# A decoder of two layers on one core: the first layer's expert results combined inside the program of the joined attentions

## The chip, the cores and the metric

The kernel runs on one core of one Trainium2 chip. The time is that of one execution on the device, in microseconds. Before the change the median of three timed runs is 2208.41 us (2206.13 to 2208.58). Engines: TensorE (PE, its weight loads PEld), VectorE (DVE), ScalarE (ACT), GpSimd (POOL) and SyncE (SP); each runs its own queue of instructions in order, and waits on semaphores that the others raise.

## The reference

B = 8 batches of S = 256 tokens with D = 256 features pass two layers; each layer is a first mixer, a cross attention over ctx and a layer of experts, with a residual sum and a normalisation behind each:

```python
x = layernorm(x + L0_attn(x))            # convolution by FFT, gates
x = layernorm(x + L0_xattn(x, ctx, ctx)) # causal cross attention, 16 heads
x = layernorm(x + L0_ffn(x))             # best 2 of 8 experts, softmax weights
x = layernorm(x + L1_attn(x))            # self attention, 16 heads of 16
x = layernorm(x + L1_xattn(x, ctx, ctx)) # per query the best 32 of 256 scores only
x = layernorm(x + L1_ffn(x))             # best 2 of 8 experts
```

Each expert layer picks two experts for a token and adds their two outputs, each times its weight, to x.

## The kernel before

decoder() issues one program (a Block) after another: spectrum, mixer, cross attention, then for layer 0 the four parts of experts(): logit_phase, place_phase, expert_phase and combine_phase; then paired_attention, which is layer 1's self and cross attention in one program, and experts() again. At the end of each program all engines meet at a barrier, and Core.clear (lines 57 to 60) clears its semaphores and meets again.

x stays in SBUF for the whole run, in x_all, 16 tiles of 128 tokens. expert_phase writes the routed outputs to ys in DRAM, the first choices of all tokens ahead of the second choices. combine_phase (line 2435 on) takes them back: ScalarE's queue loads a batch's two sets of rows into one of two halves of k_rows (line 2455), VectorE adds the first set times its weight to x (line 2479) and the second set (line 2485), takes statistics and moments (lines 133 and 138), GpSimd makes 1/sqrt of the variance (lines 144 and 147), and VectorE scales into x_all (line 154). Batches go in pairs so that one batch's deviation is made while the other is summed. For layer 1 the same code also adds x and stores the result.

paired_attention (line 1047) works batch by batch. body(i) interleaves, in 16 units u, the cross attention of batch i with the self attention of batch i + 1 and the scores of batch i + 2; names that begin with s_ are of the self attention, with c_ of the cross attention. Counts of a batch are in steps of 16 (STEP), half of one m in 8 (HALF). The order is written out by hand on each engine. In each unit VectorE makes one selection: select(i, u), line 1887, four rounds of max and match_replace over two heads (lines 1898 and 1902). It needs the scores that ScalarE copied (copy_scores, line 1756), and the drop of two units before. ScalarE then makes two exponentials with GpSimd's difference (keep, drop, subtract, lines 1765, 1773, 1234).

Ahead of body(0) stands a prologue in each engine's queue. Its steps, in the order of the data:

- GpSimd s_take(j): copy of x_all into s_xb (line 1169); TensorE s_turn_x transposes it into j_bank (line 1298); ScalarE s_take copies it to s_xT (line 1667).
- TensorE s_qk(j, m), s_v(j) project queries and keys, and values, into j_bank (lines 1313, 1316, 1332); ScalarE copies them (1685 to 1703). All of these, the turned rows and the bias use the one bank j_bank.
- s_score (line 1350) fills four banks with raw scores, VectorE s_maximum reduces them (line 1883), GpSimd split_maxima cuts the maxima in three bf16 pieces (lines 1183 to 1193), TensorE turn_maxima turns them (1357), ScalarE maxima copies them (1716), mirror makes the scores again, transposed and with the maxima subtracted (1366, 1371), ScalarE exponentials (1722), s_gather the products with the values (1383).
- s_turn_raw, s_token_rows (1395, 1738) bring them to token rows in s_tokens; GpSimd s_normalize (1197, 1201) divides, s_residual adds x, the norm follows, and c_take (1175) makes the input of the cross attention; c_turn_x, c_qk and c_score (1413) lead to copy_scores and the first selection.
- turn_bias and project_bias (1463, 1471) make the constant bias from the value bias, VectorE adds bo (1918).

ScalarE's queue begins with the loads of both attentions' weights (ws.load, wc.load, line 2550). SyncE loads a batch of ctx, and then starts six 1 MB loads of layer 1's second expert weights into w_down (prefetch). s_xT, s_val and other tiles of the attention are pieces of w_up and w_down (Carve), whose experts of layer 0 are no longer needed.

Of the kernel before, what the change touches and what calls it, by code (L numbers as in the profile page):

```python
# [22 lines left out]
ALU = mybir.AluOpType  # L23
# [3 lines left out]
P = 128  # L27
B, S, D = 8, 256, 256
N = B * S
# [80 lines left out]
class Norm:  # L110


    def __init__(self, core, tag):
        self.y = core.sb(f"{tag}_y", [P, QT, D])
# [932 lines left out]
def paired_attention(nc, a, g, ws, wc, here, there, beyond, prefetch):  # L1047
# [33 lines left out]
    with ExitStack() as stack:  # L1081
# [16 lines left out]
        s_norm = Norm(core, "s1")  # L1098
        c_probT = there.take(4 * 2 * QT * P).rearrange("p (n h k c) -> p n h k c", n=4, h=2, k=QT)
# [47 lines left out]
        with nc.Block() as block:  # L1147

            @block.sync
            def _(sp):  # L1150
# [5 lines left out]

                load(0)
                sp.wait_ge(ws.loaded, ws.loads)
# [7 lines left out]
            def _(pool):  # L1166
# [70 lines left out]
                s_take(0)  # L1237
                nc.gpsimd.memset(pieces[:, :, :], 0.0).then_inc(filled, 1)
                nc.gpsimd.memset(s_val[:, :, :], 1.0).then_inc(filled, 1)
                nc.gpsimd.memset(c_val[:, :, :], 1.0).then_inc(filled, 1)  # L1240
                s_take(STEP)
                pool.wait_ge(filled, 3)
                split_maxima(0, 0)
                split_maxima(0, 1)
                s_normalize(0, 0)
# [3 lines left out]
                c_take(0)  # L1249
                split_maxima(STEP, 0)  # L1250
                split_maxima(STEP, 1)
                pool.wait_ge(bias_ready, 1)

                def body(i, later, following, third):
                    n = i + STEP
                    for u in range(UNITS):
# [6 lines left out]
                        if u == 1 and later:  # L1263
                            c_normalize(i - STEP, 0)
                        if u == 4 and following:
                            s_normalize(n, 0)
# [27 lines left out]
            def _(pe):  # L1294
# [206 lines left out]
                pe.wait_ge(s_token_ready, STEP)  # L1501
                s_qk(STEP, 0)
# [5 lines left out]
                s_qk(STEP, 1)  # L1508
                pe.wait_ge(wc.loaded, wc.loads)
                pe.wait_ge(s_qk_ready, 2 * STEP)  # L1510
                turn_bias()
                s_score(STEP, 1, 0, s_max_ready, STEP + PAIRS)
                project_bias()
                s_score(STEP, 1, 1, s_max_ready, STEP + HALF)
                pe.wait_ge(bias_ready, 1)
                c_turn_x(0)
                c_qk(0, 0)
                c_score(0, 0, 0, s_max_ready, STEP + HALF + PAIRS)
                c_qk(0, 1)
                pe.wait_ge(c_qk_ready, STEP)  # L1520
                turn_maxima(STEP, 0)
                pe.wait_ge(maxT_ready, STEP + HALF)

                def body(i, later, following, third):
                    n = i + STEP
                    for u in range(UNITS):

                        if following:
                            if u == 0:
                                mirror(n, 0, 0, c_s_read, i)  # L1530
                            if u == 1:
                                mirror(n, 0, 1, s_exp_ready, n)
                            if u == 2:
                                c_score(i, 0, 1, s_exp_ready, n + PAIRS)
                            if u == 3:
# [1238 lines left out]
```

## Time and profile before

| what | value |
|---|---|
| median of three runs | 2208.41 us |
| the profiled execution | 2214.14 us |
| its span | 2212.3 us |
| PE busy | 1578.1 us, 71% |
| DVE busy | 1384.3 us, 63% |
| ACT busy | 800.7 us, 36% |
| POOL busy | 678.7 us, 31% |

The profile is of one execution. A timeline row gives the start in us from the span's start, the duration in us, engine, line, operation, what it writes and reads with shapes, how many instructions were merged in it, and in brackets the idle time of the engine before it and what ended that. An ACTq or SPq row is the issue of a DMA by that queue. The clock granted to TensorE is given as a share of its full 2.4 GHz. The pieces of w_up and w_down carry these names in the rows, so that s_xT and s_probT read as w_up, and the scores as w_down.

### The profile page before, as it was taken

To read this page: it belongs to the slowest core of one execution; us is meant where nothing else is said; L and a number is where in the kernel's file an instruction comes from. 1 tells how busy PE (TensorE), PEld (TensorE's weight loads), DVE (VectorE), ACT (ScalarE), POOL (GpSimd) and SP (SyncE) were. 2 spreads that over 40 slices of the span, in tenths; PEclk is the share of its full clock that TensorE was granted. 3 is DMA by queue.
4 is the path that set the end of the run, shared out by engine and by line. 5 is a ranking of instruction groups with operands and counts; after the bars stand their busy time and mean duration, and the time that the engine had idled before them with its cause. 6 is when DMAs were issued, how large, how long until landed. Compare 5 with 4: busy or idle time off the path is not lost. (4 is left out here: it accounts for less than half of the span.)

```text
span 2212.3 us, 37830 instructions
## 1 busy us (share of the span) xinstructions
PE 1578.1 (71%) x9274; PEld 1034.9 (47%) x9275; DVE 1384.3 (63%) x4509; ACT 800.7 (36%) x1710; POOL 678.7 (31%) x903
## 2 busy tenths in 40 slices
PE   5979999579999907756565656565654358999990
PEld 4855555446676603433333333333332145766660
DVE  2534444444444451699999999999999533444445
ACT  1114443111111103557575757475755321111110
POOL 1321111013332221343535353545443402223321
PEclk9989999689999956878878778787765578999995
DMA  7400000310000024000000000000020051111103
GB/s 262 143 5 11 10 9 5 115 41 33 32 32 33 28 89 149 5 1 6 1 6 0 6 0 6 0 6 1 6 115 1 1 195 43 33 33 33 33 26 116
DMA packets 57858, 92.52 MB, mean 42 GB/s; under 512 B 5968, under 2 KB 47760, under 8 KB 57232
## 3 DMA queue, kind: packets, MB, share of 16 engines
q1 hardware_dynamic: 36592, 57.50, 7.4%
q0 software_dynamic: 7488, 20.46, 2.9%
q10 hardware_dynamic: 13664, 13.38, 2.0%
q14 instruction: 84, 0.69, 0.1%
q8 instruction: 30, 0.49, 0.1%
HBM read 74.81 MB, written 16.52 MB: 41 GB/s over the span
## 5 line engine op out<-in xcount | busy, mean ns | idle before, releaser
L1423 PE MATMUL c_t<-ident,c_prob 128*128 128x128 f32 x512 | 113.2, 360 | 328.8 <-POOL c_prob L1234 328.8
L1902 DVE MATCH_REPLACE8 w_up<-c_top,w_up 128x256 f32<-128x256 f32 x768 | 308.4, 409 | 0.2 <-issue 0.2
L1234 POOL TENSOR_TENSOR c_prob<-w_up,c_prob 128x512 f32<-128x512 f32 x128 | 162.4, 1269 | 430.4 <-ACT c_prob L1773 430.4
L2373 ACT ACTIVATE e_hid<-e_raw 128x512 f32<-128x512 f32 x156 | 98.2, 630 | 530.0 <-DVE e_raw L2403 530.0
L1898 DVE MAX8 c_top<-w_up 128x8 f32<-128x256 f32 x768 | 286.8, 414 | 2.6 <-DVE c_top L1898 1.9
L2323 PE MATMUL e_u<-w_up,e_xgT 128*128 x624 | 285.6, 601 | 1.9 <-DVE e_xgT L2383 1.4
L2344 PE MATMUL e_yb<-w_down,e_hidT 128*128 x1248 | 282.5, 379 | 1.1 <-DVE e_hidT L2391 1.1
L1423 PEld LDWEIGHTS c_t<-ident,c_prob 128*128 128x128 f32 x512 | 72.7, 178 | 372.2 <-POOL c_prob L1234 315.2
L2344 PEld LDWEIGHTS e_yb<-w_down,e_hidT 128*128 128x128 f32 x1248 | 231.2, 190 | 30.7 <-issue 2.5
L2403 DVE TENSOR_TENSOR e_raw<-e_u,r_bias_up 128x512 f32<-128x512 f32 x156 | 107.9, 691 | 147.4 <-PE e_u L2323 147.4
L1773 ACT ACTIVATE c_prob<-w_up,c_neg_max 128x256 f32<-128x256 f32 x256 | 115.9, 500 | 218.7 <-DVE w_up L1902 218.6
L2323 PEld LDWEIGHTS e_u<-w_up,e_xgT 128*128 128x128 f32 x624 | 114.2, 193 | 117.7 <-issue 117.7
L2411 DVE TENSOR_TENSOR e_y<-e_yb,e_bias_down 128x256 f32<-128x256 f32 x78 | 33.1, 424 | 216.0 <-PE e_yb L2344 216.0
L2287 POOL DMA_INDIRECT ys<-e_y,e_place x78 | 77.8, 997 | 241.0 <-DVE e_y L2411 241.0
L2277 POOL DMA_INDIRECT e_xg<-x_rows,e_index x78 | 77.5, 994 | 200.8 <-PE e_x L2312 196.3
L1883 DVE TENSOR_REDUCE s_neg_max<-s_b 128x2 f32<-128x512 f32 x128 | 79.0, 681 | 63.2 <-PE s_b L1350 63.2
L1765 ACT ACTIVATE w_up<-w_down,c_neg_max 128x256 f32<-128x256 f32 x256 | 116.1, 500 | 4.5
L948 DVE TENSOR_REDUCE c_neg_max<-c_b 128x2 f32<-128x256 f32 (+1 forms) x128 | 63.6, 551 | 70.8 <-PE c_b L739 69.8
L1898 DVE MAX8 c_top<-w_down 128x8 f32<-128x256 f32 x256 | 95.4, 414 | 17.0 <-issue 12.3
L1902 DVE MATCH_REPLACE8 w_up<-c_top,w_down 128x256 f32<-128x256 f32 x256 | 102.9, 409 | 0.7 <-issue 0.2
L2391 DVE COPY e_hidT<-e_t 128x512 f32<-128x512 f32 x156 | 100.5, 685 | 4.2 <-PE e_t L2333 1.0
L1780 ACT ACTIVATE w_up<-c_t 128x512 f32<-128x512 f32 x128 | 74.8, 584 | 41.0 <-PE c_t L1423 41.0
(312 smaller groups left out, 2808.4 us busy)
## 6 DMA issues: line engine op xcount, KB each, us to landing
w_up<-in_L_up SPq DMA_DIRECT2D x16, 1024.0 KB, 14.2
w_down<-in_L_down SPq DMA_DIRECT2D x16, 1024.0 KB, 12.3
r_bias_up<-in_L_b_up SPq DMA_DIRECT2D x2, 4096.0 KB, 18.4
k_rows<-ys ACTq DMA_DIRECT2D x32, 256.0 KB, 2.8
c_cT<-in_ctxT SPq DMA_DIRECT2D x16, 256.0 KB, 2.7
x_rows<-x_all SPq DMA_DIRECT2D x2, 2048.0 KB, 8.5
x_all<-in_x ACTq DMA_DIRECT2D x1, 2048.0 KB, 13.4
e_bias_down<-in_L_b_down SPq DMA_DIRECT2D x2, 1024.0 KB, 4.6
```

The lines of the kernel that those rows point to most:

```text
L1234: nc.gpsimd.tensor_tensor(prob[:, u % 2, :, :], kept[:, u % 2, :, :], prob[:, u % 2, :, :], ALU.subtract).then_inc(c_p_ready, 1)
L1423: last = nc.tensor.transpose(t_bank[:, c:c + P], prob[:, u % 2, h, kt * P:(kt + 1) * P], g.ident[:, :])
L1765: last = nc.scalar.activation(kept[:, u % 2, h, :], scores[:, u % HALF, h, :], ACT.Exp, bias=c_neg_max[:, u % 2, h:h + 1])
L1773: last = nc.scalar.activation(prob[:, u % 2, h, :], rest[:, u % 2, h, :], ACT.Exp, bias=c_neg_max[:, u % 2, h:h + 1])
L1883: nc.vector.tensor_reduce(neg_max[:, m, qt:2 * QT:QT, j], fold(banks[j][:, :], 2), AX.X, ALU.max, negate=True).then_inc(s_max_ready, 1)
L1898: nc.vector.max(top8[:, u % 2, h, r, :], src[h]).then_inc(top_step, 1)
L1902: last = nc.vector.match_replace(rest[:, u % 2, h, :], top8[:, u % 2, h, r, :], src[h], NEG)
L2323: last = nc.tensor.matmul(up_bank[c][:, :], xgT[:, k, :], g.w_up[:, bass.ds(at, 512)], start=k == 0, stop=k == KC - 1)
L2344: last = nc.tensor.matmul(y_bank[:, 0:D], hidT[:, n, :], g.w_down[:, bass.ds(at, D)], start=n == 0, stop=n == UC - 1)
L2373: nc.scalar.activation(hid[:, c * 512:(c + 1) * 512], raw[:, c * 512:(c + 1) * 512], func)\
L2391: nc.vector.tensor_copy(hidT[:, c * half:(c + 1) * half, :], fold(t_bank[c][:, :], half))\
L2403: nc.vector.tensor_tensor(raw[:, c * 512:(c + 1) * 512], up_bank[c][:, :], r.bias_up[:, bass.ds(e * U + c * 512, 512)], ALU.add)\
```

## The change

experts() of layer 0 ends behind expert_phase: no combine_phase is issued for it. The routing weights of both layers are allocated in decoder(). paired_attention receives ys and the weights, and combines: SyncE loads the rows, in a fixed order and not in a loop, into the first part of w_down, which is free until the prefetch; the prefetch of w_down now waits for the last sums and scalings. VectorE combines batches 0 and 1 first of all, and the other three pairs behind the first eight maxima groups of batch 0; GpSimd takes the deviations accordingly. ScalarE waits for the first rows before it issues the weight loads. Further, the prologue's order is another: the bias is made ahead of the projections of batch 1; c_turn_x, c_qk and c_score of batch 0 come ahead of the second half (m = 1) of batch 1's self attention; the maxima of that half are taken behind selection 0 (VectorE, u == 0), split in GpSimd's u == 1, and turned and copied at u == 3 of the first body only.

```diff
+        k_rows = first.take(4 * TOPK * D * QT // 2).rearrange("p (s k t c) -> p s k t c", s=2, k=TOPK, t=QT)
+        k_part = fold(first.take(QT * D), QT)
+        k_norms = [Norm(core, f"k0{n}", fold(first.take(QT * D), QT)) for n in range(2)]
+        k_part_ready = core.sem("k0_part_ready")
+        k_loaded = [core.sem(f"k0_loaded{n}") for n in range(2)]
...
+                def load_rows(b):
+                    wait_reuse(sp, k_norms[b % 2].summed, b // 2 * STEP)
+                    for k in range(TOPK):
+                        sp.dma_start(k_rows[:, b % 2, k, :, :], ys[b * S + k * N:b * S + k * N + S, :]
+                                     .rearrange("(t p) c -> p t c", p=P)).then_inc(k_loaded[b % 2], 16)
+
+                load_rows(0)
+                load_rows(1)
+                load_rows(2)
                 load(0)
-                sp.wait_ge(ws.loaded, ws.loads)
+                for b in range(3, B):
+                    load_rows(b)
+                for norm in k_norms:
+                    sp.wait_ge(norm.summed, B // 2 * STEP)
+                    sp.wait_ge(norm.done, B // 2 * STEP)
                 prefetch(sp, "down")
...
-                s_take(0)
+                def combined_rstd(pair):
+                    for norm in k_norms:
+                        norm.pool_rstd(nc, pool, pair * STEP, g.minus_half)
+
                 nc.gpsimd.memset(pieces[:, :, :], 0.0).then_inc(filled, 1)
                 nc.gpsimd.memset(s_val[:, :, :], 1.0).then_inc(filled, 1)
                 nc.gpsimd.memset(c_val[:, :, :], 1.0).then_inc(filled, 1)
+                combined_rstd(0)
+                pool.wait_ge(k_norms[0].done, STEP)
+                s_take(0)
+                pool.wait_ge(k_norms[1].done, STEP)
                 s_take(STEP)
                 pool.wait_ge(filled, 3)
                 split_maxima(0, 0)
                 split_maxima(0, 1)
+                for pair in range(1, B // 2):
+                    combined_rstd(pair)
                 s_normalize(0, 0)
                 s_normalize(0, 1)
                 s_residual(0)
                 scale_rows(s_norm, 0)
                 c_take(0)
+                for norm in k_norms:
+                    pool.wait_ge(norm.done, B // 2 * STEP)
                 split_maxima(STEP, 0)
-                split_maxima(STEP, 1)
                 pool.wait_ge(bias_ready, 1)
...
+                        elif u == 1:
+                            split_maxima(n, 1)
...
                 pe.wait_ge(s_token_ready, STEP)
+                pe.wait_ge(wc.loaded, wc.loads)
+                turn_bias()
+                project_bias()
+                pe.wait_ge(bias_ready, 1)
                 s_qk(STEP, 0)
                 pe.wait_ge(s_qk_ready, STEP + HALF)
                 s_v(STEP)
                 s_score(STEP, 0, 0, s_exp_ready, HALF + PAIRS)
                 s_score(STEP, 0, 1, s_max_ready, STEP)
                 pe.wait_ge(s_v_ready, 2 * STEP)
-                s_qk(STEP, 1)
-                pe.wait_ge(wc.loaded, wc.loads)
-                pe.wait_ge(s_qk_ready, 2 * STEP)
-                turn_bias()
-                s_score(STEP, 1, 0, s_max_ready, STEP + PAIRS)
-                project_bias()
-                s_score(STEP, 1, 1, s_max_ready, STEP + HALF)
-                pe.wait_ge(bias_ready, 1)
                 c_turn_x(0)
                 c_qk(0, 0)
-                c_score(0, 0, 0, s_max_ready, STEP + HALF + PAIRS)
+                c_score(0, 0, 0, s_max_ready, STEP + PAIRS)
+                s_qk(STEP, 1)
+                pe.wait_ge(s_qk_ready, 2 * STEP)
                 c_qk(0, 1)
+                s_score(STEP, 1, 0, c_s_read, 0)
                 pe.wait_ge(c_qk_ready, STEP)
                 turn_maxima(STEP, 0)
+                s_score(STEP, 1, 1, s_max_ready, STEP + HALF)
                 pe.wait_ge(maxT_ready, STEP + HALF)
...
-                            if u == 0:
+                            if u == 0 and later:
                                 mirror(n, 0, 0, c_s_read, i)
+                            elif u == 0:
+                                mirror(n, 0, 0, s_max_ready, n + HALF + PAIRS)
...
+                                if not later:
+                                    pe.wait_ge(s_xT_ready, n + 2 * STEP)
+                                    turn_maxima(n, 1)
...
+                act.wait_ge(k_loaded[0], TOPK * 16)
                 ws.load(act)
                 wc.load(act)
...
                 s_token_rows(0, 1)
-                s_queries_keys(STEP, 0)
-                s_values(STEP)
-                s_queries_keys(STEP, 1)
                 act.wait_ge(wc.loaded, wc.loads)
                 nc.scalar.mul(bq[:, :], wc.bq[:, :], c_scale).then_inc(bq_ready, 1)
                 act.wait_ge(bvT_ps, 1)
                 nc.scalar.activation(bvT[:, :, :], fold(j_bank[:, 0:KC * P], KC), ACT.Copy).then_inc(bvT_ready, 1)
+                s_queries_keys(STEP, 0)
+                s_values(STEP)
                 act.wait_ge(bq_ready, 1)
                 act.wait_ge(bk_ready, 1)
                 c_take(0)
                 c_queries_keys(0, 0)
                 copy_scores(0, 0)
+                s_queries_keys(STEP, 1)
                 c_queries_keys(0, 1)
                 maxima(STEP, 0)
...
+                        if u == 3 and not later:
+                            maxima(n, 1)
...
+                def weigh(b):
+
+                    norm, done = k_norms[b % 2], b // 2 * STEP
+                    dve.wait_ge(k_loaded[b % 2], (b // 2 + 1) * TOPK * 16)
+                    wait_reuse(dve, norm.done, done)
+                    for qt in range(QT):
+                        last = nc.vector.scalar_tensor_tensor(
+                            k_part[:, qt, :], k_rows[:, b % 2, 0, qt, :],
+                            weights[:, b * QT + qt:b * QT + qt + 1],
+                            g.x_all[:, (b * QT + qt) * D:(b * QT + qt + 1) * D], ALU.mult, ALU.add)
+                    last.then_inc(k_part_ready, 1)
+                    dve.wait_ge(k_part_ready, b + 1)
+                    for qt in range(QT):
+                        last = nc.vector.scalar_tensor_tensor(
+                            norm.y[:, qt, :], k_rows[:, b % 2, 1, qt, :],
+                            weights[:, NT + b * QT + qt:NT + b * QT + qt + 1], k_part[:, qt, :],
+                            ALU.mult, ALU.add)
+                    last.then_inc(norm.summed, STEP)
+                    norm.vector_moments(nc, dve, done)
+
+                def combine(pair):
+                    weigh(2 * pair)
+                    weigh(2 * pair + 1)
+                    for n in range(2):
+                        k_norms[n].vector_scale(nc, dve, pair * STEP, g.x_all, (2 * pair + n) * STEP)
+
+                combine(0)
                 dve.wait_ge(filled, 3)
                 for m in range(KC):
                     for qt in range(QT):
                         s_maximum(0, m, qt)
+                for pair in range(1, B // 2):
+                    combine(pair)
                 dve.wait_ge(wc.loaded, wc.loads)
                 for m in range(KC):
                     last = nc.vector.tensor_scalar(bk[:, m, :], g.pair_mask[:, :], wc.bk[:, m:m + 1], None, ALU.mult)
                 last.then_inc(bk_ready, 1)
+                dve.wait_ge(bias_ps, 1)
+                nc.vector.tensor_tensor(bias[:, :], j_bank[:, 0:D], wc.bo[:, :], ALU.add).then_inc(bias_ready, 1)
+                s_norm.vector_moments(nc, dve, 0)
                 s_maximum(STEP, 0, 0)
                 s_maximum(STEP, 0, 1)
-                s_norm.vector_moments(nc, dve, 0)
-                s_maximum(STEP, 1, 0)
-                dve.wait_ge(bias_ps, 1)
-                nc.vector.tensor_tensor(bias[:, :], j_bank[:, 0:D], wc.bo[:, :], ALU.add).then_inc(bias_ready, 1)
-                s_maximum(STEP, 1, 1)
                 def body(i, later, following, third):
                     for u in range(UNITS):
                         select(i, u)
+                        if u == 0 and not later:
+                            s_maximum(i + STEP, 1, 0)
+                            s_maximum(i + STEP, 1, 1)
...
-        experts(nc, a, g, 0, x_rows[0], ys[0], out)
+        experts(nc, a, g, 0, x_rows[0], ys[0], None, weights[0])
...
-        combine_phase(nc, g, f"k{layer}", r, ys, layer == 1, out if layer == 1 else None)
+        if out is not None:
+            combine_phase(nc, g, f"k{layer}", r, ys, True, out)
```

## Rows read from the trace of the kernel before

**Rows 1.** Windows of the joined attentions: from:to, length, busy us (instructions) by engine, PEclk, DMA.
```profile
914.60:1746.70 832.10, 480.04 (x3374) 275.64 (x3372) 812.33 (x3224) 522.70 (x1199) 363.47 (x352) 0.76 0.03 11
```

**Rows 2.** Timeline of all engines from 788 to 827 us (start, duration, engine, line, operation).
```profile
788.87 26.32 ACTq L2455 DMA_DIRECT2D k_rows<-ys  x16
...
792.85 0.88 DVE L2479 SCALAR_TENSOR_TENSOR k_part<-k_rows,r_weights,x_all 128x256 f32<-128x256 f32 x2 [14.54 <-DMA k_rows<-ys]
...
799.23 0.71 POOL L147 TENSOR_TENSOR k_rstd<-k_var,minus_half 128x2 f32<-128x2 f32 x1
...
800.62 0.87 DVE L2479 SCALAR_TENSOR_TENSOR k_part<-k_rows,r_weights,x_all 128x256 f32<-128x256 f32 x2
...
824.11 0.71 POOL L147 TENSOR_TENSOR k_rstd<-k_var,minus_half 128x2 f32<-128x2 f32 x1
...
826.83 0.61 POOL L1169 COPY s_xb<-x_all 128x512 f32<-128x512 f32 x1 [2.02 <-POOLq L60]
```

**Rows 3.** Timeline of VectorE in the prologue.
```profile
855.18 2.48 DVE L1883 TENSOR_REDUCE s_neg_max<-s_b 128x2 f32<-128x512 f32 x4 [0.43 <-PE s_b L1350]
...
894.92 4.87 DVE L1883 TENSOR_REDUCE s_neg_max<-s_b 128x2 f32<-128x512 f32 x8 [37.00 <-PE s_b L1350]
...
914.69 0.75 DVE L1898 MAX8 c_top<-w_down 128x8 f32<-128x256 f32 x2 [4.54 <-ACT w_down L1756]
```

**Rows 4.** Instructions of line 59 from 825 to 827 us: xcount: ns min/median/max, starts.
```profile
L59 POOLq EVENT_SEMAPHORE_RANGE_CLEAR  x2: 45/99/153, 826.0 to 826.5; - x2
```

**Rows 5.** Timeline of all engines, start of the prologue.
```profile
827.49 1.12 PE L1298 MATMUL s_j<-ident,s_xb 128*128 128x128 f32 x4 [49.75 <-POOL s_xb L1169]
...
831.93 0.45 ACTq L2550 DMA_DIRECT2D c_bo<-in_L_bo  x1
...
832.49 0.60 ACT L1667 ACTIVATE w_up<-s_j 128x512 f32<-128x512 f32 x1 [61.84 <-issue]
```

**Rows 6.** Timeline of GpSimd and of ScalarE, first token rows.
```profile
877.24 2.92 POOL L1197 TENSOR_TENSOR s_inverse<-s_tokens,minus_one 128x16 f32<-128x16 f32 x1 [17.68 <-ACT s_tokens L1738]
...
880.61 0.62 POOL L1201 TENSOR_TENSOR w_up<-s_tokens,s_inverse 128x256 f32<-128x256 f32 x1 [0.45 <-POOL s_inverse L1197]
...
883.87 0.60 ACT L1738 ACTIVATE s_tokens<-s_j 128x512 f32<-128x512 f32 x1 [1.32 <-PE s_j L1395]
```

**Rows 7.** Timeline of all engines in the combine, second pair.
```profile
803.80 0.88 DVE L2479 SCALAR_TENSOR_TENSOR k_part<-k_rows,r_weights,x_all 128x256 f32<-128x256 f32 x2
...
803.88 0.49 POOL L144 TENSOR_SCALAR k_var<-k_moments 128x2 f32<-128x2 f32 x1 [3.94 <-DVE k_moments L138]
...
806.82 0.70 DVE L154 TENSOR_SCALAR x_all<-k_y,k_moments,k_rstd 128x256 f32 x2
...
807.06 0.22 POOL L144 TENSOR_SCALAR k_var<-k_moments 128x2 f32<-128x2 f32 x1 [1.81 <-DVE k_moments L138]
```

**Rows 8.** Timeline of TensorE and of GpSimd, second half of the prologue.
```profile
884.52 2.07 PE L1313 MATMUL s_j<-w_up 128*128 128x256 f32 x4 [0.74 <-ACT s_tokens L1738]
...
898.51 1.13 PE L1313 MATMUL s_j<-w_up 128*128 128x256 f32 x4
...
903.93 2.07 PE L1471 MATMUL s_j<-c_wo,c_bvT 128*128 128x256 f32 x4
...
907.90 0.66 PE L1298 MATMUL s_j<-ident,c_xb 128*128 128x128 f32 x4
...
905.63 0.61 POOL L1175 COPY c_xb<-x_all 128x512 f32<-128x512 f32 x1
```

**Rows 9.** Timeline of VectorE and of ScalarE, start of selection 2 and drop of unit 1.
```profile
926.48 0.75 DVE L1898 MAX8 c_top<-w_down 128x8 f32<-128x256 f32 x2
...
928.13 0.90 ACT L1773 ACTIVATE c_prob<-w_up,c_neg_max 128x256 f32<-128x256 f32 x2
```

**Rows 10.** Windows, columns as in rows 1.
```profile
884.00:893.00 9.00, 6.64 (x15) 4.83 (x16) 0.00 (x0) 2.22 (x4) 4.79 (x3) 0.50 0.00 0
```

**Rows 11.** DMA issues from 785 to 880 us: KB each, median us to landing.
```profile
w_down<-in_L_down SPq DMA_DIRECT2D x6, 1024.0 KB, 12.1
```

More of the change, by code:

```diff
@@ L110, with __init__ @@
 class Norm:
-    def __init__(self, core, tag):
-        self.y = core.sb(f"{tag}_y", [P, QT, D])
+    def __init__(self, core, tag, y=None):
+        self.y = core.sb(f"{tag}_y", [P, QT, D]) if y is None else y
         self.stats = core.sb(f"{tag}_stats", [P, QT, 6])
@@ L1044, in take, with paired_attention @@
         return self.tile[:, self.at - n:self.at]
-def paired_attention(nc, a, g, ws, wc, here, there, beyond, prefetch):
+def paired_attention(nc, a, g, ws, wc, here, there, beyond, first, prefetch, ys, weights):
     PAIRS = 4
@@ L1567, in body @@
                                 pe.wait_ge(c_token_ready, i - HALF)
-                            if following:
+                            if later and following:
                                 turn_maxima(n, 1)
                         if u == 1:
-                            if following:
+                            if later and following:
                                 pe.wait_ge(maxT_ready, n + STEP)
@@ L1823, in body @@
                             copy_scores(n, 0)
-                        if u == 0 and following:
+                        if u == 0 and later and following:
                             maxima(n, 1)
@@ L2553, with __init__ @@
 class Routing:
-    def __init__(self, core, layer):
+    def __init__(self, core, layer, weights):
         tag = f"r{layer}"
         self.layer = layer
-        self.weights = core.sb(f"{tag}_weights", [P, TOPK * NT])
+        self.weights = weights
         self.expert = core.sb(f"{tag}_expert", [P, ROUTED + 1], I32)
@@ L2644, in decoder @@
         g = Shared(nc, core, a)
+        weights = [core.sb(f"r{n}_weights", [P, TOPK * NT]) for n in range(2)]
         with ExitStack() as first:
@@ L2674, in prefetch, with experts @@
                     g.load_up(sp, a["L1_up"], range(6))
-            paired_attention(nc, a, g, ws, wc, here, there, beyond, prefetch)
-        experts(nc, a, g, 1, x_rows[1], ys[1], out)
-def experts(nc, a, g, layer, x_rows, ys, out):
+            paired_attention(nc, a, g, ws, wc, here, there, beyond, Carve(g.w_down, 0, 6 * UC * D), prefetch,
+                             ys[0], weights[0])
+        experts(nc, a, g, 1, x_rows[1], ys[1], out, weights[1])
+def experts(nc, a, g, layer, x_rows, ys, out, weights):
     with ExitStack() as stack:
         core = Core(nc, stack)
-        r = Routing(core, layer)
+        r = Routing(core, layer, weights)
         if layer == 0:
```

## The prediction

> **What bounds the kernel now.** I read the slices of the page first, then the busy time of the stretch of the joined attentions, then the timeline of the 126 us ahead of it, engine by engine. In the joined attentions VectorE is busy 812.33 of 832.10 us [rows 1], so each microsecond by which its first top-k selection starts earlier moves the end, and each instruction put between selections costs its full duration. Ahead of that lie two stretches in which VectorE does not set the time, and these the change rebuilds. The first is a program of its own that combines layer 0's expert results: from the first row load at 788.87 to the barrier before 826.83 [rows 2]; nothing else runs on the chip in it. The second is the prologue of the joined attentions, from 826.83 to the first selection at 914.69 [rows 2, 7]. It is a chain over TensorE, ScalarE and GpSimd; VectorE is idle in it for 37.00 us at one stretch [rows 5]. The reader is to see there a serial chain with a hole of 37 us on the very engine that the stretch before it keeps busy.
>
> The sum is made against the profiled execution: 2214.14 us, span 2212.3, which is 5.7 us above the median of the three timed runs. A difference is carried over to that median, 2208.41.
>
> **Part 1, the combine moves in.** Before, the chain waits for all four pairs of batches. After, the attention program starts where the combine started, and only the first pair stands in the chain. One barrier and clear of semaphores is now added ahead of the start: two such clears took from 825.8 to the start at 826.8 [rows 3], so one is put at 0.45; bounds 0.3 and 1.0. From first load to the second inverse deviation of the first pair it is 799.94 - 788.87 = 11.07 us (799.23 + 0.71) [rows 2]. GpSimd takes the deviations of both batches before its copy of batch 0, so the copy s_xb starts at 788.87 + 0.45 + 11.07 + 0.1 = 800.5, against 826.83: **26.3 us saved**. The loads now come from SyncE's queue, which has nothing else to issue; their four issues are the same work. ScalarE's eleven weight loads wait for the first rows and go out from 793.3 on, 0.52 us each, done at 799.0. The three memsets of GpSimd fall into the wait for the first moments.
>
> **Part 2, a stall goes.** Before, TensorE had turned the first batch at 827.49 + 1.12 = 828.61, but ScalarE was issuing its last weight load at 831.93 and copied it only at 832.49 [rows 4]. After, its queue is empty at 799.0 and the turned batch is there at 802.3, so the copy follows at once: 832.49 - 828.7 = **3.8 us saved**. What is late next would be the weights of the first projection; they are issued 8 us before they are used, against 6.4 us before. Bounds 2.8 and 3.8. Up to here every later step stands 30.1 us earlier.
>
> **Part 3, the other three pairs.** They stand behind the first maxima on VectorE. Those end at 855.18 + 2.48 = 857.66 [rows 5], after the shift 827.6. Three pairs took 824.85 + 0.73 - 800.62 = 24.96 us [rows 2], so VectorE is done at 852.6, while its next maxima are wanted at 894.92 - 30.1 = 864.8. On VectorE the hole hides them; without it they would cost 25. GpSimd is another matter: its queue takes the deviations in order, and the last comes 824.82 - 800.62 = 24.2 us after the start, at 851.8 [rows 2]. Behind it waits the first token normalisation, ready at 877.24 - 30.1 = 847.1. It runs from 851.9 to 855.9 (881.23 - 877.24 = 4.0), and ScalarE's second copy to s_tokens waits for that result; it would have started at 883.87 - 30.1 = 853.8 [rows 6]. **Cost 2.1 us**; bounds 0 and 5, as the pairs run quicker or slower than in their own loop.
>
> The Trainium skill, page "SBUF — State Buffer", section "SBUF: two separate sides", says that VectorE and GpSimd share a port pair as an exclusive lock, which a two-input VectorE instruction takes, and also a one-input one in its two-port mode. The rows agree on the first: k_var takes 0.49 us while k_part runs, and 0.22 while the scaling of x_all runs, so the scaling here does not hold the pair [rows 8]. If it did, the two last scalings (0.73) would stand ahead of the normalisation and part 3 would cost 2.8 in place of 2.1.
>
> **Part 4, the bias goes ahead.** turn_bias, the copy, project_bias, the sum and its wait now stand ahead of the projections of batch 1, where TensorE was at 884.52. Every instruction on TensorE queues behind it. Two transposes 0.6, copy 0.4, project_bias 2.07 at the low clock [rows 7], the sum 0.4 and hand-overs 0.5: **cost 4.0 us**; at the high clock 2.7.
>
> **Part 5, a third of batch 1's work leaves the path.** From 898.51 to 907.90 TensorE did the second projection of batch 1, its two score groups and the bias, all ahead of turning batch 0 for the cross attention [rows 7]. After, c_turn_x follows the score group that ends at 898.51: **9.4 us saved**, bounds 7 and 10.5. Its input is not late: the normalised rows were ready at 906.24 with the moments at 899.71 behind the maxima; now the moments come ahead of them, and the rows are ready some 6 us before use. From c_turn_x to the first selection stays 914.69 - 907.90 = 6.8.
>
> **Part 6, what is put off comes back.** Between selections 0 and 1 VectorE now does eight maxima, twice 2.45 us, and waits some 0.8 for the first, as TensorE issues their scores behind the second projections: **cost 5.7 us**, bounds 4.9 and 7.5. Further in batch 0 ScalarE has the maxima copy and the exponentials to do with less lead. Before, the second drop ended at 929.03, 2.5 us after its selection [rows 9]; I count 4 to 4.5 now, and a later selection stalls only above 5.8, the length of one. Cost 0.
>
> Sum: 26.3 + 3.8 - 2.1 - 4.0 + 9.4 - 5.7 = **27.7 us saved**. The first selection should start near 881.2 and the second near 892.8. From there to the end instructions and waits are those of before. 2208.41 - 27.7 = **2180.7 us**; a profiled execution like that of before would show 2186.4.
>
> **Rivals.** *A: the clock.* On TensorE the granted clock was 0.98 from 843 to 853 and 0.50 from 884 to 893, in both cases with the engine busy in well over half of the stretch [rows 10], so the levels can fall otherwise on the moved chain. If the groups that ran at the high level here run at the low one, two transposes groups and four projections go from about 1.0 to 1.9 each: c_turn_x 0.5, c_qk 2, the second projections 3.5, some 6 us in all: 2187. If bias, projection and values of batch 1 run at the high level, 1.4 + 1.6 + 1.6 come back: 2176. Chance 0.17, two thirds on the slow side. *B: ScalarE falls behind in batch 0.* If its lead is used up, each of the 14 later units adds what it lacks; 0.5 to 1 us each gives 7 to 14 us: 2188 to 2195. For it speaks the bunching in part 6, against it that VectorE waited only 4.54 us for ScalarE, ahead of the first selection. Chance 0.12. *C: more is hidden than I count.* The hold of GpSimd and the wait in part 6 vanish: 2178. Chance 0.08. *D, slower than before: the rows pace the combine.* A batch's rows may load only after the sum of the batch two before. If a load took long to land, two pairs would stretch, GpSimd would hold all of the attention behind them, and the gain is gone once each pair takes 8.3 + 14 = 22 us, that is, loads landing after about 18 us in place of the 3.98 between issue and first use [rows 2]. The longest seen are the w_down loads of 1024 KB with 12.1 [rows 11], and those are now issued after the combine. With 20 us the time is 2212. Chance 0.02.
>
> **How the numbers follow.** The forecast has 0.61. With rivals A to C its sum spreads over 2176 to 2191; the bounds of parts 1 to 6, taken together as if half of them fell one way, give 2175 to 2188. The range is 2174 to 2191. 0.2% is 4.4 us, about what a measurement of this kernel can tell from no change; faster by more than that has 0.96, no difference 0.02, slower 0.02 (D).
>
> **What would show it.** No program between the last scatter and the attentions; s_xb about 11.5 us after the first row load; the copy after the first transposes with an idle time that TensorE ended; six more batches combined in the hole of VectorE; s_inverse released by GpSimd's own k_rstd and not by s_tokens; the first selection 6.8 us behind c_turn_x; eight reductions between selections 0 and 1; no idle time of VectorE in selections 2 to 15 of batch 0. Wrong would be: a hole of VectorE behind the combine of over 20 us together with a late s_inverse, stalls in batch 0, or expert phases of another length than before.

## The result, and the profile after

The changed kernel takes 2184.61 us (median of four runs, 2181.51 to 2187.71) against 2208.09 (four runs, 2206.13 to 2208.58) for the kernel before in the same session: a ratio of 0.9892 [0.9879, 0.9905], 23.5 us saved. The forecast was 2180.7 in a range of 2174 to 2191. Groups of rows are named below as they are numbered ahead of the prediction; where the prediction says rows 3, 4, 5, 7 and 8, its numbers stand in groups 4, 5, 3, 8 and 7 in turn (its 914.69 in group 3).

The profiled execution took 2183.49 us. Its page:

```profile
span 2181.7 us, 37723 instructions
...
PE 1591.2 (73%) x9274; PEld 1045.4 (48%) x9275; DVE 1385.0 (63%) x4509; ACT 799.4 (37%) x1710; POOL 679.4 (31%) x903
```

Its span is 30.6 us shorter than before's, 7.1 more than the timed gain. The last scatter of layer 0 shows why: 771.91 here, 779.11 in the execution of before. Nothing ahead of it was changed, so 7.2 us are a difference between two executions. From that scatter to the end of the span it is 1409.8 against 1433.2, 23.4 us less, which is the timed gain. All comparisons below therefore count from the last scatter or from the first row load, never from the span's start.

The start, from the timeline of all engines (columns as in [rows 2]):

```profile
771.91 0.99 POOL L2355 DMA_INDIRECT ys<-e_y,e_place  x1 [2.46 <-DVE e_y L2479]
...
782.42 6.22 SPq L1165 DMA_DIRECT2D w_down<-ys  x6
...
792.99 0.61 POOL L1187 COPY s_xb<-x_all 128x512 f32<-128x512 f32 x1
...
794.88 0.60 ACT L1703 ACTIVATE w_up<-s_j 128x512 f32<-128x512 f32 x1 [31.41 <-PE s_j L1328]
```

GpSimd copies batch 0 10.6 us after the first row load, not 38 as before [rows 2], and ScalarE's copy now waits for TensorE's turned batch, no longer for its own DMA issues [rows 5].

The hole of VectorE and what stood behind it on GpSimd:

```profile
819.77 0.87 DVE L1949 SCALAR_TENSOR_TENSOR w_down<-w_down,r_weights,x_all 128x256 f32<-128x256 f32 x2
...
841.07 0.70 DVE L154 TENSOR_SCALAR x_all<-w_down,k_moments,k_rstd 128x256 f32<-128x256 f32 x2
841.31 0.22 POOL L144 TENSOR_SCALAR k_var<-k_moments 128x2 f32<-128x2 f32 x1 [1.69 <-DVE k_moments L138]
841.68 0.71 POOL L147 TENSOR_TENSOR k_rstd<-k_var,minus_half 128x2 f32<-128x2 f32 x1
842.36 2.91 POOL L1215 TENSOR_TENSOR s_inverse<-s_tokens,minus_one 128x16 f32<-128x16 f32 x1
842.43 0.73 DVE L154 TENSOR_SCALAR x_all<-w_down,k_moments,k_rstd 128x256 f32<-128x256 f32 x2 [0.65 <-POOL k_rstd L147]
...
844.79 1.09 PE L1425 MATMUL s_j<-ident,w_up 128*128 128x128 f32 x4 [0.86 <-ACT w_up L1764]
845.41 0.62 POOL L1219 TENSOR_TENSOR w_up<-s_tokens,s_inverse 128x256 f32<-128x256 f32 x1
846.15 0.60 ACT L1774 ACTIVATE s_tokens<-s_j 128x512 f32<-128x512 f32 x1 [1.51 <-POOL w_up L1219]
```

The other three pairs lie wholly in the hole of [rows 3], and s_inverse starts as soon as the last k_rstd is done. ScalarE's second s_tokens is released by GpSimd's product, done at 846.03; TensorE's turned tokens, the other thing it needs, were done at 845.88, only 0.15 us before. Behind them the chain on TensorE, from the bias to the second selection:

```profile
846.80 0.69 PE L1493 MATMUL s_j<-ident,c_bv 128*128 128x128 f32 x2 [0.93 <-ACT s_tokens L1774]
...
850.55 2.08 PE L1343 MATMUL s_j<-w_up 128*128 128x256 f32 x4 [0.52 <-DVE c_bias L1981]
...
865.66 1.11 PE L1328 MATMUL s_j<-ident,c_xb 128*128 128x128 f32 x4
867.54 2.07 PE L1343 MATMUL s_j<-c_xT,c_wq 128*128 128x256 f32 x4 [0.77 <-ACT c_xT L1703]
...
875.65 0.75 DVE L1936 MAX8 c_top<-w_down 128x8 f32<-128x256 f32 x2 [8.70 <-ACT w_down L1792]
884.02 4.87 DVE L1921 TENSOR_REDUCE s_neg_max<-s_b 128x2 f32<-128x512 f32 x8 [2.43 <-PE s_b L1380]
888.81 0.74 DVE L1936 MAX8 c_top<-w_down 128x8 f32<-128x256 f32 x2
```

c_turn_x takes 1.11 us and the projection 2.07; the same transposes took 0.66 before [rows 8], and a group of four projections 1.13 or 2.07, by the granted clock [rows 8]. That is the reading on which the rest turns. The windows of the changed kernel (columns as in [rows 1]) from the second s_tokens to c_turn_x, to selection 0, to selection 1:

```profile
846.15:865.66 19.51, 15.09 (x38) 8.20 (x38) 5.01 (x11) 3.42 (x7) 9.40 (x9) 0.59 0.93 301
865.66:875.65 9.99, 7.75 (x23) 4.49 (x23) 1.29 (x4) 2.73 (x6) 1.72 (x6) 0.50 0.00 0
875.65:888.81 13.16, 10.78 (x40) 6.09 (x40) 10.73 (x33) 5.06 (x10) 0.00 (x0) 0.86 0.01 2
```

and the same three stretches of the kernel before:

```profile
883.87:907.90 24.03, 18.68 (x63) 10.70 (x63) 8.82 (x18) 5.17 (x10) 10.49 (x14) 0.73 0.00 0
907.90:914.69 6.79, 4.54 (x25) 2.92 (x25) 2.25 (x4) 2.72 (x6) 0.07 (x1) 1.00 0.00 0
914.69:920.46 5.77, 3.25 (x26) 1.56 (x24) 5.77 (x24) 3.75 (x9) 1.71 (x6) 1.00 0.01 3
```

The moved chain saves 4.5 us in the first stretch, then loses 3.2 and 7.4. In the second, which holds the same steps of the chain as before (c_turn_x, c_qk, c_score and ScalarE's copies), TensorE was granted half its speed (1.2 GHz) throughout; before it had all of it (2.4 GHz). "The level" below is this granted speed, low or high. The DMA share of 0.93 in the first stretch is the prefetch of w_down, which the changed kernel issues from 843.25 on; before, nothing moved there.

### The profile page after: what moved, and what is told of

Its sections match the earlier page's. It is cut to its first block and busy times, and to the rows that moved or that the text cites. A ratio compares the mean times of both kernels' runs of the same rounds, so it can differ in the third digit from the quotient of the medians.

```text
span 2181.7 us, 37723 instructions
## 1 busy us (share of the span) xinstructions
PE 1591.2 (73%) x9274; PEld 1045.4 (48%) x9275; DVE 1385.0 (63%) x4509; ACT 799.4 (37%) x1710; POOL 679.4 (31%) x903
```

## The experiments

Theory after this reading: moving the combine gives all of the gain (some 30 us), the new order of the prologue is worth nothing by its placement, and here it loses some 6 us because TensorE runs at the low level behind the bias. Rivals: the loss is that of one execution; it comes from the transfers or the pairs that lie beside the chain; the order pays and the combine gives less. Times are medians; "to selection 1" counts from the first row load.

**after_again**, the changed kernel once more. 

> The changed kernel once more, beside the other three. Expected 2181 to 2188 us and a gain of 23.5 over the kernel before. From the first row load to selection 1 its first trace showed 106.4 us, 25.2 less than before; expected again within 1 us if TensorE is granted the same levels at the same places, and up to 5 us shorter if the level from 861 to 889 was chance.


2184.62 us (six runs, 2179.6 to 2185.3), 0.9888 [0.9871, 0.9906]. The three windows show 0.59, 0.50 and 0.86 again, and from s_tokens to selection 1 it takes 42.2 us (42.7 the first time, 36.6 before). The loss belongs to the kernel and not to one execution. Its earlier part, from ScalarE's first copy to the second s_tokens, was 2.9 us longer (54.16 against 51.27): TensorE was at 0.67 from 805 to 815, where the first trace has 0.98. Such a step moves a single execution, and is why the profiles are read by stretches.

**combine_only** keeps the combine inside, with the prologue's order of before. **order_only** keeps the combine in its own program, with the new order.

The cut from combine_only leaves out waits and scores that stay where they are:

```diff
 # combine_only, TensorE; the other engines follow
-                turn_bias() ; project_bias() ; pe.wait_ge(bias_ready, 1)
                 s_qk(STEP, 0) ; s_v(STEP)
-                c_turn_x(0) ; c_qk(0, 0) ; c_score(0, 0, 0, ...)
                 s_qk(STEP, 1)
+                turn_bias()
+                s_score(STEP, 1, 0, ...)
+                project_bias()
+                s_score(STEP, 1, 1, ...)
+                pe.wait_ge(bias_ready, 1)
+                c_turn_x(0) ; c_qk(0, 0) ; c_score(0, 0, 0, ...)
```

> The combine moved in, the prologue in its old order. Theory T1 (the new order costs by its placement: ready instructions queue behind others at any clock): in the first trace the move gave 30.4 to the first copy and the order took 3.6, gave 8.3, took 3.2 and 7.4, together 5.9 lost, so this kernel gains about 29 over before, near 2179 us. Theory T2 (the order is worth about nothing, the loss is TensorE's low clock level on a chain that now lies elsewhere): the chain from 861 on runs low here too, gain 24 to 25, near 2184 us, with c_turn_x to the first selection again near 10 us.

> The prologue in its new order, the combine in its own program as before. T1: slower than before by 4 to 6 us, near 2213. T2: within 2 us of before, 2207 to 2210, as the levels fall as in the trace of before, high from 893 on. By my forecast's own terms (4.0 and 5.7 lost, 9.4 saved) 2208.4.


combine_only: 2180.09 us (five runs), 0.9872 [0.9852, 0.9891]. order_only: 2211.05 (twelve runs), 1.0009 [0.9999, 1.002]. So the combine alone brings more than the whole change (by 4.5 us; the two intervals overlap, and a second run stands below), and the order alone brings nothing. The windows of combine_only:

```profile
848.35:872.18 23.83, 18.48 (x62) 10.53 (x62) 8.82 (x18) 5.17 (x10) 10.48 (x14) 0.74 0.76 244
872.18:878.97 6.79, 4.55 (x25) 2.91 (x25) 2.26 (x4) 2.72 (x6) 0.07 (x1) 1.00 0.01 2
878.97:885.02 6.05, 3.44 (x27) 1.75 (x26) 5.87 (x24) 4.03 (x9) 1.71 (x6) 1.00 0.01 1
```

They are those of before within 0.3 us, with the DMA share at 0.76 against nothing, and the copy to the second s_tokens, beside which the pairs lie, takes 51.15 us against 51.38: neither the prefetch nor the pairs slow the chain. And those of order_only:

```profile
878.68:896.88 18.20, 13.78 (x38) 7.95 (x38) 5.01 (x11) 3.43 (x7) 9.41 (x9) 0.64 0.00 0
896.88:905.36 8.48, 6.24 (x25) 3.90 (x25) 1.29 (x3) 2.72 (x6) 1.72 (x6) 0.80 0.00 0
905.36:916.33 10.97, 8.58 (x39) 4.88 (x38) 10.65 (x33) 4.95 (x10) 0.00 (x0) 0.96 0.00 1
```

In sum 37.65 us against 36.59 before and 42.66 in the changed kernel. The instructions are the same as in the changed kernel; 5.0 us go with the granted clock. Neither of the theories T1 and T2 holds whole. The low level does not come with the place of the chain alone (T2), as combine_only has its chain in the new place and keeps the level of before. And of the 4 to 6 us that the new order would cost at any clock (T1), order_only shows 1.1 in these stretches and 2.9 between the medians, where the interval of its ratio just reaches no change.

**no_cover** puts all four pairs ahead of the first maxima, on VectorE and GpSimd: what the hole hides. VectorE's part of the edit:

```diff
-                combine(0)
+                for pair in range(B // 2):
+                    combine(pair)
                 ... first maxima of batch 0 ...
-                for pair in range(1, B // 2):
-                    combine(pair)
```

> The changed kernel with all four pairs combined ahead of the first maxima, so that the hole of VectorE no longer hides three of them. If the hole hides them, their whole time comes back: 22.6 us in the trace of the changed kernel (from the first sum to the last deviation), so 2184.6 + 22.6 = 2207. If the gain came mostly from elsewhere (one program less, the free queue of ScalarE), it stays under 2195.


2207.25 us (twelve runs, 2199.54 to 2214.95), 0.9996 [0.9981, 1.0011]: 22.6 us more than the changed kernel, as expected from the length of three pairs in its trace (842.39 - 819.77). But that it fits to a tenth is luck, as the trace shows:

```profile
821.28 0.60 ACT L1702 ACTIVATE w_up<-s_j 128x512 f32<-128x512 f32 x1 [57.69 <-PE s_j L1327]
```

ScalarE's first copy comes 38.74 us after the first row load (782.54) and not 12.46, so the three pairs cost 26.3 us where they stand in the chain. From that copy to the second s_tokens it took 2.4 us more, from s_tokens to selection 1 only 35.90 us at 0.79, 0.80 and 0.97, which is 6.8 less, and behind it 1.75 more: 23.7 between the traces. The hole hides all three pairs; what it hides is worth 26.3 us, and part of it came back through the level.

**bias_early** is combine_only with the bias ahead of batch 1's projections, the two halves in the old order. **free_bias** tries a better place for the bias: its matmuls in a bank of their own, ahead of that chain.

```diff
 # free_bias, against combine_only
-        last = nc.tensor.matmul(j_bank[:, 0:D], bvT[:, k, :], ...)
+        last = nc.tensor.matmul(t_bank[:, 0:D], bvT[:, k, :], ...)
 # VectorE
                 combine(1) ; combine(2)
+                nc.vector.tensor_tensor(bias, t_bank[:, 0:D], wc.bo, ALU.add)
                 combine(3)
```

> The kernel with the combine moved in and the old prologue order (2180.1 us), but with the bias made ahead of the projections of batch 1, as the change does; the two halves of batch 1 stay in the old order. If the bias is what the new order loses: near 2184.6, the changed kernel. If the order of the halves is: near 2180. By the terms, 3.6 put on the chain and some 2 taken off it at its old place, 2182, with the other 2.5 in the halves.

> The same kernel with the bias made while VectorE combines, in a bank that the prologue does not use, so that it stands on no chain: two transposes ahead of the first products with the values, the product ahead of the wait for the first token rows, the sum ahead of the last pair. If the bias delayed c_turn_x in the old order: 2 to 3 us less than 2180.1, near 2177.5. If the maxima of VectorE set that place anyway: 2179 to 2180.


bias_early: 2187.75 (four runs), 0.9902 [0.9886, 0.9919], with s_tokens to selection 1 at 45.9 us. Its window up to c_turn_x, with the same 62 instructions as combine_only's, takes 30.82 us at a granted 0.61 and not 23.83 at 0.74:

```profile
846.59:877.41 30.82, 23.62 (x62) 12.97 (x62) 10.31 (x20) 5.18 (x10) 10.55 (x14) 0.61 0.58 189
```

So the bias ahead costs 9.2 us here in the trace (45.91 against 36.67) and 7.7 between the medians, not 4, and the time is above both of those expected; TensorE's busy time rose by 5.1 for the same instructions, and the exchange of the halves gives 3 back. free_bias: 2183.95 (four runs), 0.9893 [0.9877, 0.991], a miss: VectorE waited for the bias before it took up the last pair,

```profile
838.52 0.42 DVE L1970 TENSOR_TENSOR c_bias<-c_t,c_bo 128x256 f32<-128x256 f32 x1 [2.88 <-PE c_t L1500]
```

so s_inverse came 3.2 us later than in the changed kernel (63.16 against 59.94 from the first row load), and the level from c_turn_x to the first selection was 0.68.

**warm_after** and **warm_combine** add to the changed kernel and to combine_only transposes that nobody reads, into a bank that is free then: 34 ahead of the first s_turn_x, 2 to 5 in each place where TensorE waits.

```diff
+                def fill(n):
+                    for _ in range(n):
+                        nc.tensor.transpose(c_o[:, 0:P], g.ident[:, :], g.ident[:, :])
+
+                fill(34)
                 s_turn_x(0)
+                fill(2)
```

> The changed kernel with extra transposes of the identity into an unused bank, 34 ahead of the first turning of x and 2 to 5 in each of TensorE's waits of the prologue; nothing reads them. Theory clock: the low level of TensorE from 839 to 889 costs c_turn_x to selection 0 3.2 us and the wait behind selection 0 some 2; if busier waits bring it to 2.4 GHz the stretch from the first row load to selection 1 falls from 106.4 to below 101, and the time to 2179 or less, the more as the first projections run at 2.4 GHz too. Theory placement: the levels do not follow, or the chain is bound elsewhere, and the time stays at 2184.6 or rises by what the extra work delays, up to 5 us.

> The same extra transposes in the kernel with the combine moved in and the old order (2180.1 us; 100.4 us from the first row load to selection 1). Theory clock: about 4 to 6 us less, 2175, as its first projections, and those at 799 and 850, ran at 1.2 GHz. Theory placement: 2180 or up to 5 us more.


warm_after: 2176.53 (four runs), 0.9856 [0.984, 0.9873], 8.1 us below the changed kernel. warm_combine: 2177.56 (four runs), 0.9859 [0.9842, 0.9875]. With the added work the changed kernel's stretches take 17.06, 9.03 and 10.97 us, 37.1 in all, at 0.70, 0.66 and 0.99, and the two orders are within 1 us of each other. Their levels are not the same (0.80, 1.00 and 1.00 in warm_combine), so what placement is worth at one level no run shows; these two and order_only put it at a few us at most. warm_combine gained 2.5 over the first combine_only, which was not clear against the next run.

**combine_again**, combine_only once more. 

> The kernel with the combine moved in and the old order, once more, beside three others. If the new order costs what the first traces show (selection 1 at 106.4 and 109.3 us after the first row load against 100.4): 2178 to 2182 us, 4 to 5 below the changed kernel's 2184.6, and selection 1 again near 100.4. If the difference was between executions: 2184.


2177.78 (four runs), 0.9853 [0.9829, 0.9877]. So the old order is 4.5 and 6.8 us faster than the changed kernel: its nine times lie between 2176.6 and 2182.4, the changed kernel's ten between 2179.6 and 2187.7. And warm_combine's extra work alone gives nothing that can be measured. Its trace shows two reasons. VectorE had the first rows 5.63 us after the first row load and not 3.65, so ScalarE's first copy came 2.0 us later; the quicker clock only made that good (first s_tokens at 56.13, against 56.09 in combine_only). Then the second s_tokens waited for GpSimd.

**hold_lifted** is the changed kernel with GpSimd's first token normalisation ahead of the last pair's deviations; **warm_lifted** has that edit in warm_combine.

```diff
-                for pair in range(1, B // 2):
-                    combined_rstd(pair)
+                combined_rstd(1)
+                combined_rstd(2)
                 s_normalize(0, 0)
+                combined_rstd(3)
```

> The changed kernel with the first token normalisation of GpSimd put ahead of the deviations of the last pair. My forecast gave the hold on GpSimd 2.1 us; the trace shows ScalarE's second copy to s_tokens at 51.3 us after its first copy, as before the change (51.4), so it cost nothing. By the forecast 2.1 us less than 2184.6; by the trace 0 to 0.3 less, and the copy waits for TensorE and no longer for GpSimd.

> The old order with the combine moved in, the extra transposes (2177.6 us), and the hold on GpSimd lifted as above. With the extra transposes TensorE waited 3.25 us for the second copy to s_tokens, which GpSimd's deviations held. If that hold ate what the quicker clock gave: selection 1 at 97 instead of 100.2 us after the first row load, near 2174.5. If the chain then waits elsewhere (the deviations of the last pair, VectorE): 2177.


hold_lifted: 2182.1 (four runs), 0.9873 [0.9849, 0.9897], 2.5 us below the changed kernel, inside the intervals of both. Its s_inverse starts 3.1 us earlier (56.87 against 59.94), and yet the second s_tokens only 0.2 (63.50 against 63.73): TensorE at the low level, with its s_o group at 3.64 us, was late by itself, so the hold cost nothing. What its trace gained came behind:

```profile
849.17:867.36 18.19, 13.77 (x38) 7.91 (x38) 5.31 (x14) 3.42 (x7) 9.40 (x9) 0.64 0.98 315
867.36:875.84 8.48, 6.24 (x25) 3.88 (x25) 1.29 (x4) 2.72 (x6) 1.72 (x6) 0.80 0.21 65
875.84:886.80 10.96, 8.58 (x39) 4.88 (x38) 10.74 (x32) 4.94 (x10) 0.00 (x0) 0.96 0.01 2
```

These are order_only's stretches to 0.02 us, at the same levels, though the DMA share is 0.98 in the first where order_only has none. With the instructions and the transfers both accounted for, the level is what is left of the difference to the changed kernel.

warm_lifted: **2170.7** (five runs, 2168.7 to 2171.6), 0.9822 [0.9801, 0.9842], the lowest median of all: 13.9 us below the changed kernel, 36.3 below the kernel before in the same session (2206.97). Two rows each of the timelines of ScalarE and of TensorE show the mechanism. warm_combine:

```profile
848.14 0.60 ACT L1787 ACTIVATE s_tokens<-s_j 128x512 f32<-128x512 f32 x1 [3.60 <-POOL w_up L1219]
...
848.79 1.65 PE L1342 MATMUL s_j<-w_up 128*128 128x256 f32 x3 [3.25 <-ACT s_tokens L1787]
```

warm_lifted:

```profile
844.38 0.60 ACT L1788 ACTIVATE s_tokens<-s_j 128x512 f32<-128x512 f32 x1 [0.86 <-PE s_j L1425]
...
845.03 1.13 PE L1343 MATMUL s_j<-w_up 128*128 128x256 f32 x4 [0.52 <-ACT s_tokens L1788]
```

ScalarE waits for TensorE where it waited for GpSimd, TensorE waits 0.52 us and not 3.25, and the projections behind take 1.13 us for four instead of 1.65 for three. The window from there to c_turn_x:

```profile
844.38:864.70 20.32, 16.55 (x76) 9.57 (x74) 11.11 (x25) 5.18 (x10) 11.90 (x16) 1.00 0.85 274
```

The granted clock is 1.00 all through, and the stretch takes 20.3 us against 23.8. So 2.7 us of the gain are the hold itself (s_tokens at 60.90 and not 63.64 from the first row load), and 3.4 come with the level that is kept behind it. Not run: the old order with the hold lifted and no added work. In combine_only TensorE was done 0.2 us before GpSimd there, as in the changed kernel, so by the hold alone little is to be gained; whether the level would rise is open. Nor was the new order run with both, though in warm_after too the second s_tokens waited 3.53 us for GpSimd.

**warm_bias** moves the bias into its own bank in warm_lifted. 

> The same, and the bias off the chain in its own bank, with its sum behind the last pair and not ahead of it, which in the first try delayed the deviations by 3.2 us. In the old order project_bias stands between the two score groups of the second half, 2.0 us at 1.2 GHz: selection 1 another 1.5 to 2.5 us earlier than in the kernel beside it, near 2172.5. If the maxima of VectorE or c_xb set that place: no difference to it.


2173.04 (five runs, 2169.67 to 2176.76), 0.9832 [0.981, 0.9853]: no gain. The bias left the chain, and the stretch from c_turn_x to selection 0 fell to a granted 0.71 and took 8.81 us instead of 6.80.

## Why the prediction was right, and where it missed

The sum by its own steps, from the last scatter of layer 0 to the end of the span, from the traces of before and after:

| step | forecast | measured |
|---|---|---|
| parts 1 and 2: combine in, ScalarE's stall gone | +30.1 | +30.4 |
| part 3: hold of GpSimd | -2.1 | +0.1 |
| part 4: bias ahead | -4.0 | -3.75 |
| part 5: second half off the path | +9.4 | +8.3 |
| c_turn_x to selection 0 | 0 | -3.2 |
| part 6: maxima between selections 0 and 1 | -5.7 | -7.4 |
| behind selection 1 | 0 | -1.05 |
| sum | +27.7 | +23.4 |

*Parts 1 and 2.* The first copy of ScalarE comes 12.46 us after the first row load and not 43.62: 31.16. The start itself comes 10.51 us after the last scatter and not 9.76, so the added barrier and clear cost 0.75 where the forecast had 0.45. "The copy follows at once" held: the idle time of 31.41 us ends with TensorE.

*Part 3.* The hole hid all pairs; without it ScalarE's first copy comes 26.3 us later (no_cover), where the forecast had 25. The step that missed is the hold. Its cause was seen rightly, since s_inverse was released by k_rstd and not by s_tokens, but the prediction took ScalarE's second copy to hang on GpSimd alone. TensorE was as late there, at its low level (845.88 against GpSimd's 846.03): the second s_tokens came 51.27 us after ScalarE's first copy, and 51.38 before. The three pairs also took 22.6 us and not 24.2. Where TensorE is fast the hold does cost, 2.7 us in warm_combine: the forecast had a true wait in a place where another one covered it.

On the shared port, k_var took 0.22 us at 841.31, all of it beside the scaling of 841.07, and the scaling of 842.43 took its 0.73 although s_inverse, from 842.36 on, was running. The Trainium skill ("SBUF — State Buffer", "SBUF: two separate sides") has whichever starts first, a GpSimd instruction or a VectorE one that takes the shared pair, keep it to its end, so that the other blocks. In neither pair of rows did one hold the other, so the scaling does not take the pair here, as the prediction took it.

*Part 4* held in the trace of the changed kernel, 3.75 us, because TensorE was at the low level there on both sides of the comparison, as the forecast had assumed. bias_early shows what that sum could not: with the halves in the old order the same edit takes the level from the work behind it, and costs 9.

*Part 5* gave 15.1 us in place of 23.4, 8.3 saved; the rest went in projections and scores at the low level.

*From c_turn_x to selection 0, and part 6:* the steps that failed. The prediction said that the first "stays 914.69 - 907.90 = 6.8", durations of rows at 2.4 GHz, and that VectorE would wait 0.8 us for the put-off scores. TensorE was granted 0.50, so the first took 9.99 us, and the second half's projections reached VectorE with 2.43 us of wait. Rival A named this mechanism, with its price of some 6 us for c_turn_x, c_qk and the second projections, and gave it 0.17, two thirds of that on this slow side, and the time 2187. It happened, at 3.2 and 1.7 us. What the runs show in the forecast's place is 2184.6, between that rival and the forecast. The instructions were counted rightly; what was wrong is the level at which they were priced. By the table the sum missed by 4.3 us: 3.2, 1.7 and part 5's 1.1 too little, and 1.05 behind selection 1, together 7.05, against 2.75 that parts 1 to 4 gave more than forecast. Most of the 2.75 is the hold that another wait covered, which the sum did not foresee: that the time came so near the forecast is in that part luck.

*Behind selection 1* batch 0 took 0.45 us longer and the rest of the kernel 0.6. Rival B, ScalarE falling behind, did not happen: from selection 1 to selection 16 it took 98.41 us, against 97.96. Rival D did not either: the rows never paced the combine. Of rival C one half came, the hold, and not the other: the wait in part 6 grew to 2.43 us.

*The change as a whole.* By the prediction's own terms the order of the prologue was worth -0.3 us (9.4 - 4.0 - 5.7) and the combine the rest. That split is what order_only (+0.1%, within what can be told) and combine_only (28.1 us saved, forecast 28.0) show. What the sum of two separate parts could not show is that they don't add: from s_tokens to selection 1 the order costs 1.1 us in its own program, and 6.0 and 5.5 in the two pairs of traces once the combine has moved in. Between the medians it is 2.9 against 4.5 and 6.8, a smaller difference.

What stays open is what makes the level fall in the changed kernel. Busy shares of the stretch don't tell it apart: the second window of the changed kernel is busy for 7.75 of 9.99 us at 0.50, and warm_lifted's first for 16.55 of 20.32 at 1.00. hold_lifted and the changed kernel run the same instructions from the second s_tokens on, and the wait ahead differs by 0.2 us, yet one gets 0.80 and the other 0.50.

## What to carry to other kernels

Ahead of a chain of short matmuls with waits between them, price each at both clock levels seen in the profile, and don't carry the level of a row to a place where its neighbours changed; an edit of order that is worth nothing on paper can still cost 5 us through the clock. A hole of the engine that bounds the rest is the place for a whole small program (three pairs of 22.6 us here, hidden entirely), but look at the other engine whose queue the moved work passes, and let the chain's own instruction go first there. Time the parts of a change apart: here one half carried more than the whole.

## What the runs showed of the hardware

TensorE's granted clock could be kept up by work that nobody reads: with 34 transposes ahead of the chain and 2 to 5 in each wait, and the 3.2 us wait for GpSimd gone, the granted clock was 1.00 from the second s_tokens to selection 1, and the time fell to 2170.7 us. With the wait left in, the same transposes left it at 0.80 up to c_turn_x. The added work had a price at the start: in the four kernels with it VectorE had the first rows 5.20 to 5.63 us after the first row load, in the ten others 3.35 to 4.29; why they land later no run shows. One more clear and barrier at the end of a program cost 0.75 us (10.51 against 9.76 from the last scatter to the first row load). In the fourteen traces the last scatter of layer 0, whose code is the same in all, stands between 769.56 and 779.11, so that a single profile tells the gain of such a change only by stretches.
